# A graph-attention kernel on one core: VectorE's message product issued behind the selection of its slot

## The edit

In each slot VectorE's message product moves from between the two Mish products to behind the selection of the slot. The later items of the slot (row product, scans, difference) stay behind both. No instruction is added or removed, and no wait differs.

```diff
@@ slot(i, g), VectorE
                         dve.wait_ge(y_free, fourth.count(1, 1))
                         scale_rows(fourth.buf, fourth.count(1))
 
-                    j, h = behind(i, g, 9)
-                    if j.exists:
-                        dve.wait_ge(p_done, j.count(1, 1))
-                        held = s_buf[:, j.buf, h:TILES:GROUPS, :]
-                        sent = held[:, :, 0:D].rearrange("p j (h c) -> p j h c", h=HEADS)
-                        dve.tensor_tensor(sent, sent, held[:, :, D:ROW][:, :, :, None].broadcast_to(
-                            [P, width(h), HEADS, HD]), ALU.mult).then_inc(msg_done, 1)
-
                     if g == 1 and fourth.exists:
                         refine_b(fourth.count(1))
 
@@ behind the second Mish product and the selection
                             last = dve.tensor_scalar(sel[:, j.buf, t, :], node_col[:, :], dl[:, j.buf, t:t + 1], None,
                                                      ALU.is_equal)
                         last.then_inc(sel_done, 1)
+
+                    j, h = behind(i, g, 9)
+                    if j.exists:
+                        dve.wait_ge(p_done, j.count(1, 1))
+                        held = s_buf[:, j.buf, h:TILES:GROUPS, :]
+                        sent = held[:, :, 0:D].rearrange("p j (h c) -> p j h c", h=HEADS)
+                        dve.tensor_tensor(sent, sent, held[:, :, D:ROW][:, :, :, None].broadcast_to(
+                            [P, width(h), HEADS, HD]), ALU.mult).then_inc(msg_done, 1)
```

## What the kernel has to compute

```python
sent = einsum('ed,dhk->ehk', nodes[senders], Wi) + bi
recv = einsum('ed,dhk->ehk', nodes[receivers], Wj) + bj
h = mish(sent + recv)                      # x * tanh(softplus(x))
logits = einsum('ehk,k->eh', h, a_w) + a_b
unnorm = exp(logits - segment_max(logits, receivers)[receivers])
weights = unnorm / segment_sum(unnorm, receivers)[receivers]
out = segment_sum(sent * weights[:, :, None], receivers)
return layernorm(x + out)
```

## The kernel as it stood

| | us |
|---|---|
| median of 3 runs (2598.84 to 2605.14) | 2603.74 |
| the profiled execution's own time | 2602.37 |
| its span | 2600.7 |
| TensorE busy | 2334.9 (90%) |
| VectorE busy | 2154.5 (83%) |
| ScalarE busy | 1969.1 (76%) |
| GpSimd busy | 1875.1 (72%) |
| message products, L1140, 428 of them, mean 1146 ns | 490.6 |
| Mish products, L1112, 856 of them, mean 642 ns | 549.3 |

### Profiler output for the unedited kernel

The page is one execution under the profiler, slowest core; times in us unless marked ns, Lnnn a source line. Parts: engine busy times, 40 slices in busy tenths (PEclk is TensorE's granted clock), DMA queues, the critical chain, the costliest instruction groups (busy, mean ns, idle before and its releaser), DMA issues.

```text
span 2600.7 us, 61105 instructions
## 1 busy us (share of the span) xinstructions
PE 2334.9 (90%) x17807; PEld 1762.2 (68%) x17807; DVE 2154.5 (83%) x5603; ACT 1969.1 (76%) x3301; POOL 1875.1 (72%) x1829
## 2 busy tenths in 40 slices
PE   3996899999999999999999999999999999999997
PEld 2775667676667666767677667666766676667775
DVE  4876788888888888888888888888888888888887
ACT  1444888888888887878887788787877888888884
POOL 2656777777777777777777777777777777777770
PEclk8998999999999999999999999999999999999999
DMA  6886444443434433333343333333333433343431
GB/s 178 290 294 209 119 120 120 120 120 117 120 119 117 120 117 115 117 112 115 117 118 112 115 116 116 114 116 116 115 109 116 117 115 116 117 118 113 124 111 31
DMA packets 167573, 330.18 MB, mean 127 GB/s; under 512 B 46331, under 2 KB 92001, under 8 KB 167378
## 3 DMA queue, kind: packets, MB, share of 16 engines
q0 software_dynamic: 90208, 252.28, 32.2%
q1 hardware_dynamic: 77202, 76.35, 9.8%
HBM read 273.42 MB, written 56.64 MB: 127 GB/s over the span
## 4 chain that ended last, share of the span: by engine, by line
PE 45%; DVE 23%; issue 20%; ACT 7%; DMA 2%; POOL 2%; DVEq 1%; POOLq 0%; SPq 0%; ACTq 0%
PE pm L951 13%; DVE h_buf L1112 10%; PE z_ps L888 10%; PE z_ps L891 9%; ACT e_buf L749 6%; PE pm L903 4%; PE pm L924 4%; DVE s_buf L1140 3%; PE z_ps L848 2%; DVE sel L1175 2%; POOL s_buf L657 2%; DVE y_buf L1101 2%; DMA received_rows<-rhl 1%; DVE e_buf L1122 1%; DVE y L1181 1%
## 5 line engine op out<-in xcount | busy, mean ns | idle before, releaser
L657 POOL DMA_INDIRECT s_buf<-sent_rows,src_i x1605 | 1756.0, 1094 | 559.6 <-issue 437.9
L951 PE MATMUL pm<-s_buf,sel 128*128 128x264 f32 x3210 | 807.0, 394 | 2.1 <-DVE y L1181 2.1
L749 ACT ACTIVATE e_buf<-z_ps 128x1024 f32<-128x1024 f32 (+1 forms) x428 | 415.4, 971 | 372.4 <-PE z_ps L891 366.7
L888 PE MATMUL z_ps<-ident,s_buf 128*128 128x128 f32 x3210 | 513.7, 280 | 194.7 <-DVE h_buf L1112 182.7
L951 PEld LDWEIGHTS pm<-s_buf,sel 128*128 128x128 f32 x3210 | 578.8, 191 | 93.0 <-issue 3.5
L888 PEld LDWEIGHTS z_ps<-ident,s_buf 128*128 128x128 f32 x3210 | 382.8, 142 | 372.9 <-DVE h_buf L1112 287.2
L1122 DVE TENSOR_SCALAR e_buf<-e_buf 128x1024 f32<-128x1024 f32 (+1 forms) x428 | 315.6, 737 | 359.2 <-ACT e_buf L749 243.1
L891 PE MATMUL z_ps<-selT,r_buf 128*128 128x512 f32 (+1 forms) x1712 | 593.2, 428 | 0.0
L1112 DVE SCALAR_TENSOR_TENSOR h_buf<-e_buf,z_ps 128x512 f32<-128x512 f32 (+1 forms) x856 | 549.3, 642 | 0.1
L1140 DVE TENSOR_TENSOR s_buf<-s_buf 128x1024 f32<-128x1024 f32 (+1 forms) x428 | 490.6, 1146 | 0.0
L761 ACT ACTIVATE e_buf<-e_buf 128x1024 f32<-128x1024 f32 (+1 forms) x428 | 427.0, 998 | 64.6 <-DVE e_buf L1122 59.2
(11 more groups left out here) (107 smaller groups left out, 1446.3 us busy)
## 6 DMA issues: line engine op xcount, KB each, us to landing
r_buf<-received_rows SPq DMA_DIRECT2D x107, 256.0 KB
s_buf<-sent_rows,src_i POOLq DMA_INDIRECT x1605
received_rows<-rhl POOLq DMA_DIRECT2D x98, 256.0 KB, 3.2
x_buf<-in_x_dram SPq DMA_DIRECT2D x106, 128.0 KB, 2.5
out_dram<-y_buf SPq DMA_DIRECT2D x106, 128.0 KB, 2.0
sent_rows<-sr POOLq DMA_DIRECT2D x98, 128.0 KB, 3.0
xt<-in_x_dram SPq DMA_DIRECT2D x97, 128.0 KB, 3.4
sel<-dst_padded POOLq DMA_DIRECT2D x3, 781.5 KB, 6.0
```

Of the source, the lines that this page charges most:

```text
L657: pool.indirect_dma_start(out=s_buf[:, k, t, 0:D], out_offset=None, in_=s_dram, in_offset=bass.IndirectOffsetOnAxis(ap=src_i[:, k, t:t + 1 ...
L749: act.activation(e_buf[:, par, :, 0:cols], z_ps[:, par, :, 0:cols], ACT.Exp).then_inc(exp_done, 1)
L888: pe.matmul(z_ps[:, par, hf, t * P:(t + 1) * P], s_buf[:, k, g + GROUPS * t, f], ident[:, :], is_transpose=True, start=t == 0, stop=False)
L951: last = pe.matmul(acc_ps, sel[:, j.buf, t, :], s_buf[:, j.buf, t, :], start=t == 0, stop=h == GROUPS - 1 and t + GROUPS >= TILES)
```

## Forecast, written ahead of the run

The prediction took a ring of waits through VectorE, TensorE and ScalarE, not one engine's throughput, as the limit; 0.25 to 0.3 us in each of 107 windows, 27 to 32 us off 2603.74, gave 2575 us, range 2535 to 2606.

## Measured

The edit cost 1.4% of the run time.

The changed kernel takes 2636.82 us (median of 4 runs, 2635.37 to 2637.91) against 2603.74: ratio 1.0135, 95% interval 1.0122 to 1.0149. The profiled execution has a span of 2636.2 us.

The account below looks back on a forecast made before the run.

Parts of the forecast that it names:

- The step that failed: On GpSimd: it waited 121.7 us for anything but its own issue, 1.1 us a window, enough for a small gain.
- The ring: Second slot: waits through VectorE, TensorE, ScalarE; without the message, second Mish product up to 1.2 us sooner, cut about 0.25 us.
- the second slot's term: Second slot: exponential and next cut move by about 0.25 us, since TensorE idled only 0.24 us before the sum's second half.
- the third slot's: Slot after the second: TensorE idled 1.08 us, but the wait only moves from the sum to VectorE's scans.
- The shield: Row product, scans and difference stand behind the message before and after, which shields against harm; no size given.
- The way to the other side: Late message holds back the accumulation needing it, 1.22 us a window: near 2700 us, or 2610 to 2620; slower 0.12.
- a quarter of that loss: Milder case of the held-back accumulation: other work hides most of the delay, giving 2610 to 2620 us.
- its own 100 us: Full loss from the held-back accumulation: about +130 us less 30, giving near 2700 us.

## Looking back

### Why the prediction was wrong

The prediction gave 2575 us, a gain of 27 to 32 us; the change took 2636.82 us, 33 more than before.

**The main cause.** Behind the selection, the message product holds GpSimd's gathers longer. A gather that begins early in VectorE's message, which reads both its operands from SBUF, ends 0.82 us behind the message, and takes 1.6 us instead of 0.95. About as many gathers begin inside a message in both orders (397 before, 415 after), but in the new place more of the message is still to run then: 366 of 1605 gathers took over 1.4 us, before 196. The gathers' mean went from 1094 to 1165 ns, GpSimd's waits for anything but its own issue from 121.7 to 7.3 us, and GpSimd came to set the pace (64% of the chain that ended last, before 2%). Of the 113 us that the gathers grew by, 83 lie with those that begin inside a message. This is shown by exchange: with the order of the change kept and only the message's factor read from PSUM (the weights are then left out), the message was as long, the 413 gathers that began inside one took 0.945 us on average, the mean of all fell to 988 ns and the kernel took 2508.39 us, 128 us less than the change. The Trainium skill ("SBUF — State Buffer", section "Who interferes with whom") says that a VectorE instruction with two SBUF inputs contends with a GpSimd instruction that reads SBUF, and one with at most one SBUF input, outside the two-port modes, does not; the traces agree, with 1.61 us against 0.95 us for a gather (its row numbers, src_i, lie in SBUF) that begins inside the message.

**The step that failed: "GpSimd waited 121.7 us, 1.1 us a window, enough for a small gain".** This step counted GpSimd's spare time correctly and took the gathers' own time as given. But 1094 ns was not what an undisturbed gather takes: that is 0.945 us, and of the 239 us that all 1605 took beyond it, 179 fell to the 397 that began inside a message: GpSimd waiting for VectorE, recorded as busy time. With the message moved, a gather took 71 ns more on average, and 15 gathers a window make 1.1 us of that, all that GpSimd had to spare; its issue time, in which it waited for nothing the profile shows, also grew by 50.5 us (437.9 to 488.4 us). From the first gather to the last its busy and idle time went from 1756.0 + 559.6 to 1869.1 + 495.7 us, 49.2 longer. The span grew by less, 35.5 us (2600.7 to 2636.2): the last gather ended 57.8 us before the end of the span before and 42.3 us after.

**The ring: mechanism right, size too small.** The prediction saw a ring of waits: TensorE's sum waits for VectorE's second Mish product, ScalarE's exponential for the sum, and VectorE's cut for the exponential. That the message between the Mish products lengthened this ring, and that it leaves it, was right: with the factor in PSUM in both orders, so that the message holds no gather, the late message was faster by 81.05 us (2589.44 to 2508.39), not 27 to 32. One place where the term was too small is the distance from one cut (L1122) to the next in the second slot. The cuts of the kernel before:

```profile
1005.03 0.69 DVE L1122 TENSOR_SCALAR e_buf<-e_buf 128x1024 f32<-128x1024 f32 x1 [1.36 <-ACT e_buf L749]
...
1010.47 0.90 DVE L1122 TENSOR_SCALAR e_buf<-e_buf 128x1024 f32<-128x1024 f32 x1 [0.77 <-issue]
...
1015.86 0.61 DVE L1122 TENSOR_SCALAR e_buf<-e_buf 128x768 f32<-128x768 f32 x1
```

The distance was 1010.47 - 1005.03 = 5.44 us. With the late message and its factor in PSUM:

```profile
1020.51 0.69 DVE L1122 TENSOR_SCALAR e_buf<-e_buf 128x1024 f32<-128x1024 f32 x1 [1.59 <-ACT e_buf L749]
...
1022.78 0.72 PE L891 MATMUL z_ps<-selT,r_buf 128*128 128x512 f32 x2
...
1023.33 0.60 PE L888 MATMUL z_ps<-ident,s_buf 128*128 128x128 f32 x4
...
1024.44 1.02 ACT L749 ACTIVATE e_buf<-z_ps 128x1024 f32<-128x1024 f32 x1 [0.30 <-PE z_ps L891]
...
1025.50 0.69 DVE L1122 TENSOR_SCALAR e_buf<-e_buf 128x1024 f32<-128x1024 f32 x1 [0.17 <-ACT e_buf L749]
...
1030.52 0.53 DVE L1122 TENSOR_SCALAR e_buf<-e_buf 128x768 f32<-128x768 f32 x1
```

That is 1025.50 - 1020.51 = 4.99 us, 0.45 less, where 0.25 to 0.3 had been forecast. The prediction let the second half of the sum start no earlier than the recorded end of the first (an idle time of 0.24 us in the trace); here it starts at 1023.33, while the first half is recorded until 1023.50. Ends of matmuls overlap in the records, so an idle time read from them is less than what can be gained. The third slot, for which no gain was forecast, went from 5.39 us (1010.47 to 1015.86) to 5.02 (1025.50 to 1030.52); its cut began behind scans in both kernels, and part of the shorter way is the first cut itself, 0.69 us instead of 0.90. Over all 107 windows, the two kernels with the factor in PSUM differ by 61.0 us in the second slot (5.50 to 4.93 us from cut to cut) and by 24.6 in the third; the first gave 6.9 and the fourth cost 9.0, 83.5 us in sum from the first cut to the last. So the second slot's term was half of what it came to, and the third slot's was put at nothing. Beyond the one window shown, why is open.

**The shield: nothing speaks against it.** The prediction held that the row product, scans and difference stand behind the message in both orders, so that its lateness does not delay them. With the late message and its factor in PSUM the kernel lost nothing to lateness that shows, and in the third slot TensorE's wait moved from the sum to the carry product that needs the scans, as said:

```profile
1030.66 0.38 PE L937 MATMUL pm<-fwd,from_before 128*128 128x1 f32 x2 [0.71 <-DVE bwd L1196]
```

**The way to the other side: right in sign, wrong in mechanism.** It named near 2700 us, or a quarter of that loss, 2610 to 2620 us, through an accumulation held back by the late message. A quarter of its own 100 us would be about 2629 us, and the measured 2636.82 lies outside the 2610 to 2620; that it comes near is luck. The loss came through the gathers: the accumulation's weight loads waited 5.4 us for the message in the whole span.

```profile
L951 PEld LDWEIGHTS pm<-s_buf,sel 128*128 128x128 f32 x3210 | 576.5, 190 | 98.3 <-DVE s_buf L1176 5.4
```

**The sum as measured:** 81 us gained by the ring, 128.4 us lost to the hold in the late place (2636.82 - 2508.39) where the early place loses 15.5 (2604.96 - 2589.44): -81.05 + 128.43 - 15.52 = +31.9 us, against +33 measured in the first comparison. The three terms add up to the difference of the two kernels by the way they are formed; what they show is the size of each.

That the place and not the late order as such decides is shown by the message ahead of the selection instead of behind it, with both operands in SBUF: 2524.23 us, a gain of 3%. Why so much of the message is left in the place behind the selection is read from the trace only: there 360 of 428 messages begin in the last 0.15 us of a gather or in the 0.30 us between two, so the next gather begins early in the message. Nothing was run that shifts the gathers alone.

### What to carry to other kernels

Busy time of an engine that issues gathers can hold waits for another engine: look for two values of one instruction's time (here 0.95 and 1.6 to 1.9 us), find what ran during the long ones, and count that share as something that a move on the other engine can change. An engine with 1.1 us a window to spare is close to being the limit, and a change that frees a ring should be judged by the engine that then comes next. Where two-operand SBUF work on VectorE runs beside gathers, an operand from PSUM, or another place in the slot, is worth a trial.

### What the runs showed of the hardware

- The message holds a gather only at its beginning. With the message ahead of the selection, 239 messages began 0.3 us or more into a gather, and none of these gathers took over 0.954 us; gathers begun early in the message ended 0.82 us behind it (1023.47 against 1022.65, 1019.02 against 1018.20). The Trainium skill ("SBUF — State Buffer", section "SBUF: two separate sides") says that whichever of the two starts first gets the port pair that they share for the whole instruction, and the other fully blocks. The traces differ: a message of 768 elements that began 0.32 us into a gather ran its usual 0.95 us, and so did the gather, so neither waited.
- Reading one factor from PSUM instead of SBUF left the message's time as it was (1142 ns against 1147) and took its hold on the gathers away (988 ns against 1165). Gathers that overlap VectorE's cut still end 0.12 or 0.82 us behind it there (269 of them), which no run tests.
